# Node rows normalised again by ScalarE inside the gated unit instead of stored by the first phase, with four further edits to the order of work

## The chip, the core and the metric

One core of one Trainium2 chip. The metric is the device time of one execution in microseconds (us). Engines: PE is TensorE's matmul, PEld its weight load, DVE VectorE, ACT ScalarE, POOL GpSimd, SP SyncE, which here issues the plain DMAs.

## The reference

x has 50,000 nodes of 128 floats, and there are 12,500 edges src to dst (sorted by dst). LN is a normalisation of a row to mean 0 and variance 1 without weights. Four layers follow each other:

```python
h = relu(LN(x)); x = x + cheb(cheb(h))            # each: relu(h @ W0 - segsum(norm * h[src], dst) @ W1 + b)
h = relu(LN(x)); x = x + gated(h)                 # messages m = segsum(h[src] @ W_msg.T + b_msg, dst)
    # msg = m + mean(h over all nodes); r, z, n gates of (msg @ w_ih.T, h @ w_hh.T)
    # out = LN((1 - z) * n + z * h) * gamma + beta + m
h = relu(LN(x)); x = x + film(h)                  # segsum(relu(gamma * (h[src] @ W_rel) + beta), dst) + bias + h @ loop_w
h = relu(LN(x)); x = x + segsum(h[src], dst) @ W_neigh.T + b + h @ W_self.T
```

Rows of nodes that no edge points to see only the dense part. The kernel therefore treats all nodes as "node blocks" and recomputes the rows of destinations, and the source rows of edges, in lists of their own.

## The kernel before

A block is 512 rows: 128 partitions x 4 (TPB). There are 98 node blocks, 25 edge blocks (source rows in edge order, names with "s" or "e") and 28 destination blocks of 112 x 4 rows (names with "d"). Intermediate rows lie in HBM: `n_x1`, `n_x2` for nodes, `d_x0`, `d_h1`, `d_x1`, `d_x2`, `d_x3` for destinations, `s_...` for edges, and `n_h2`, `d_h2`, the rows of x after the first layer, normalised and rectified.

Three phases, each its own block of instructions closed by a barrier. First, 0 to 925 us: degrees, a table, the look-up of rows by POOL (L1320), the edges' first convolution s0a, the destinations' d0a, the second convolution s0b and d0b, and beside them FirstNodes ("n", L767), which does both convolutions' dense parts for all node blocks, stores `n_x1`, and normalises the result again (L887 calls L246) for two purposes: the sum over all rows, which PE forms (needed for the mean), and the store of `n_h2` (L806). d0b does the same for its rows (L577, L422, `d_h2`). Second, 925 to 1757 us: s1 makes the messages while the gated unit Gru ("g", L1574) works through 126 items, 98 node and 28 destination blocks. Each item loads h from `n_h2` or `d_h2` and x from `n_x1` or `d_x1`; PE transposes h (turn, L1809), ACT lifts it from PSUM (L1753), PE forms the gates (L1837), ACT applies sigmoid and tanh (L1768, L1775, L1786), PE turns the result back (L1853, L1854), DVE takes the moments, POOL raises the variance to -1/2 (L234), and ACT scales (L1794). Third, 1757 to 2790 us: the film stage f (L1872), the destinations' d2, the edges' s3 and the scatter stage d3, and beside them LastNodes ("n", L2083), which does layers three and four for a node block: k=0 and k=1. For each k: statistics on DVE, normalisation on ACT (apply, four instructions of L246 with a column scale and bias), turn on PE (L2181), lift on ACT (L2161), product on PE, addition on DVE (L2142).

**Order.** Each stage hands every engine a list of (lag, function); `weave` (L28) walks a plan of (stage, place) and calls at place p the functions for block p - lag. What the calls issue on an engine is done there in that order, waiting on semaphores. The plan is made by `woven` (L2276): places of the edge stages stand in a fixed order, and node places are shared out among them by a weight for each (`each`), or by a fixed number (`share`).

**Moments.** `Moments.apply` (L244 and L246) gives four ACTIVATE Relu with scale rstd and bias shift, one for each of a block's four tiles. These columns live in rings (L167).

**Fetch.** Destination rows of x enter by a stage of its own (L1444): POOL gathers four times 112 rows (L1463) into a ring of three blocks, SP stores them as `d_x0`, and d0a loads them (L392, `load`) from there. s0a and d0a share a ring of seven blocks (`e.DX`, tile `a_e_x`); `x_free` (L376) is the wait for a free slot. d0a's places and Fetch's run side by side in the plan. In the third phase the five weights are loaded by a stage `weights` ahead of everything.

Of the kernel before, what the change touches and what calls it, by code (L numbers as in the profile page):

```python
# [12 lines left out]
P = 128  # L13
# [268 lines left out]
class RowStage(Stage):  # L282
# [3 lines left out]
    def __init__(self, w, c, e, name, rows, count, *, before=None, source=None, fetch=None, mend=None, keep=None,  # L286
                 norm=True, extra=None, sums=None, update=None, bias=None, relu=False, out=None,
                 message=None, message_scale=None, message_bias=None, message_out=None, total=None, normed_out=None, scatter=None,
                 scatter_after=None, power=False, source_ready=None, scales=None):
# [5 lines left out]
        self.total, self.normed_out, self.scatter, self.scatter_after, self.power = total, normed_out, scatter, scatter_after, power  # L295
        self.source_ready, self.scales = source_ready, scales
# [25 lines left out]
        if total is not None:  # L322
            self.ln2 = Moments(w, e.ln, f"{name}_ln2", count, rows=rows, tally=e.tally)
            self.normed, self.summed = e.tally("normed", count), e.tally("summed", count)
            self.normed_stored = e.landing("normed_stored", e.DH, count)
# [33 lines left out]
    def finished(self, eng):  # L359

        if self.updates:
            self.stored.wait_all(eng, self.count)
        if self.message is not None:
            self.msg_stored.wait_all(eng, self.count)
        if self.keep is not None:
            self.kept.wait_all(eng, self.count)
        if self.total is not None:
            self.normed_stored.wait_all(eng, self.count)
# [7 lines left out]
    def x_free(self, eng, b):  # L376
        if b >= self.e.DX:
# [4 lines left out]
    def sync(self, sp):  # L382
        e = self.e

        def load(b):
            if self.source_ready is not None:
                self.source_ready(sp, b)
            elif b == 0 and self.before is not None:
# [12 lines left out]
        def load_window(b):  # L401
            if b == 0 and self.source_ready is not None and self.before is not None:
# [17 lines left out]
        def store_normed(b):  # L420
            self.normed.wait(sp, b + 1)
            sp.dma_start(slot_rows(self.normed_out, b, self.rows), e.hn[0:self.rows, b % e.DH]).then_inc(self.normed_stored.of(b), 16)  # L422

# [7 lines left out]
        if self.total is not None:  # L431
            steps.append((self.mult_lag + 4, store_normed))
        return steps + [(self.mult_lag + 2, store)]

    def gpsimd(self, pool):
        nc = self.nc

        def bring(b):
# [3 lines left out]
            else:  # L442
                if b == 0 and self.before is not None:
# [28 lines left out]
    def vector(self, dve):  # L472
# [68 lines left out]

        f, m = self.first, self.mult_lag
        if self.total is not None:
            return [(m + 1, finish), (m + 2, inverse2), (m + 1, statistics2), (m + 2, shifts2), (m + 1, parts2), (m + 1, spreads2),
                    (m + 1, variance2)]
# [11 lines left out]
    def scalar(self, act):  # L557
# [14 lines left out]
        def apply2(b):  # L572
            self.y_ready.wait(act, b + 1)
            if b >= e.DH:
                self.summed.wait(act, b - e.DH + 1)
                self.normed_stored.wait(act, b - e.DH)
# [190 lines left out]
class FirstNodes(Stage):  # L767


    DX, DY, DH, D2, G = 13, 5, 2, 4, 2  # L770

    def __init__(self, w, c, count, source, out, normed_out, total, tail):
        self.w, self.c, self.nc, self.count, self.source, self.out, self.normed_out, self.total, self.tail = (
            w, c, w.nc, count, source, out, normed_out, total, tail)
# [6 lines left out]
        self.loaded, self.stored, self.normed_stored = (  # L781
            w.landing("n_loaded", self.DX), w.landing("n_stored", self.DY), w.landing("n_normed", self.D2))
# [4 lines left out]
    def finished(self, eng):  # L787
        self.stored.wait_all(eng, self.count)
        self.normed_stored.wait_all(eng, self.count)

    def sync(self, sp):
# [12 lines left out]
        def store_normed(b):  # L804
            sp.wait_ge(self.normed, b + 1)
            sp.dma_start(node_rows(self.normed_out, b), self.h2[:, b % self.D2]).then_inc(self.normed_stored.of(b), 16)  # L806

        return [(0, load), (12, store), (15, store_normed)]

    def vector(self, dve):  # L810
# [45 lines left out]
        def shifts2(b):  # L856
            self.ln2.shifts(dve, b)

        return [(11, finish), (2, statistics), (11, statistics2), (2, parts), (11, parts2), (2, spreads), (11, spreads2),
                (2, variance), (11, variance2), (3, inverse), (12, inverse2), (3, shifts), (12, shifts2)]  # L860

    def scalar(self, act):
# [20 lines left out]
        def apply2(b):  # L883
            act.wait_ge(self.y_ready, b + 1)
            if b >= self.D2:
                act.wait_ge(self.summed, b - self.D2 + 1)
                self.normed_stored.wait(act, b - self.D2)  # L887
# [556 lines left out]
class Fetch(Stage):  # L1444


    D = 3

    def __init__(self, w, c, count, table, out, x):
        self.c, self.nc, self.count, self.table, self.out, self.x = c, w.nc, count, table, out, x  # L1450
        self.brought, self.kept = w.landing("fetch_brought", self.D, TPB), w.landing("fetch_kept", self.D)
        self.last_lag = 1

    def finished(self, eng):
        self.kept.wait_all(eng, self.count)

    def gpsimd(self, pool):
        def bring(b):
            if b >= self.D:
                self.kept.wait(pool, b - self.D)  # L1460
            for t in range(TPB):
                i = b * TPB + t
                self.nc.gpsimd.indirect_dma_start(  # L1463
                    out=self.x[0:SIDE, b % self.D, t], out_offset=None, in_=self.table,
                    in_offset=bass.IndirectOffsetOnAxis(ap=self.c.side_row[0:SIDE, i:i + 1], axis=0),
                    bounds_check=self.table.shape[0] - 1, oob_is_err=False).then_inc(self.brought.of(b), 16)
        return [(0, bring)]

    def sync(self, sp):
        def keep(b):  # L1470
            self.brought.wait(sp, b)
            sp.dma_start(slot_rows(self.out, b, SIDE), self.x[0:SIDE, b % self.D]).then_inc(self.kept.of(b), 16)
        return [(1, keep)]


# [1074 lines left out]
```

## Time and profile before

| what | value |
|---|---|
| median of 3 runs | 2791.93 us (2789.8 to 2795.35) |
| the profiled execution | 2791.35 us, span 2789.6 us |
| mean granted TensorE clock | 0.937 of full speed |
| moved by DMA | 488.22 MB, mean 175 GB/s |
| PE / DVE / ACT / POOL busy | 82% / 76% / 64% / 44% |

How to read it: the share of an engine over the span is an average over stages that have different limits, so the busy time is taken stage by stage, then the waits of the stage's engines and single instructions. In a timeline a figure in brackets is how long the engine stood idle before the instruction, with what released it. "issue" is time in which the engine waited for nothing that the profile shows. In the code tiles carry the phase's letter in front: `a_`, `b_`, `c_`; `e_` is the edge and destination stages' tile, `n_` the nodes' and `g_` the gated unit's; `c_arena` holds the tiles of the third phase's edge stages.

### The profile page before, as it was taken

What the parts mean: (1) busy time and instruction counts of PE and PEld (TensorE: products, weight loads), DVE (VectorE), ACT (ScalarE), POOL (GpSimd) and SP (SyncE); (2) the same over time, 40 slices, a digit from 0 to 9 for tenths busy, and PEclk for the clock granted to TensorE, in tenths of its full rate; (3) what the DMA queues carried; (4) which work ended last, traced back from release to release, by engine and by line L of the source; (5) the groups of instructions that cost most, each with busy time, mean ns of one, the idle gap of its engine ahead of it and who ended that gap; (6) DMA issues with size and microseconds to landing.
All of it is one profiled execution on the core that took longest, in us unless ns stands there. A gap on an engine that the chain in (4) does not pass through costs nothing. (4 is left out here: it accounts for less than half of the span.)

```text
span 2789.6 us, 51944 instructions
## 1 busy us (share of the span) xinstructions
PE 2292.2 (82%) x14788; PEld 1871.1 (67%) x14940; DVE 2134.0 (76%) x8343; ACT 1798.3 (64%) x4538; POOL 1240.4 (44%) x1193
## 2 busy tenths in 40 slices
PE   5667877888899588999999998199999998877663
PEld 1356666777789456667777665188999988766663
DVE  9778877674567289998888999488888878887541
ACT  1278887885587477665555666256666668899741
POOL 7767777717500488221111222565444000265176
PEclk8879997998999699999999999599999999999887
DMA  4477768988999655554444443344544339854672
GB/s 122 128 204 214 228 183 240 300 267 253 276 281 294 179 150 169 168 165 126 140 137 136 132 152 114 118 116 122 144 130 131 110 99 283 245 163 137 177 199 67
DMA packets 626103, 488.22 MB, mean 175 GB/s; under 512 B 51242, under 2 KB 514597, under 8 KB 625812
## 3 DMA queue, kind: packets, MB, share of 16 engines
q1 hardware_dynamic: 593044, 453.29, 54.8%
q0 software_dynamic: 32768, 31.53, 5.0%
q8 instruction: 124, 2.03, 0.3%
q14 instruction: 167, 1.37, 0.2%
HBM read 291.59 MB, written 213.95 MB: 181 GB/s over the span
## 5 line engine op out<-in xcount | busy, mean ns | idle before, releaser
L234 POOL TENSOR_TENSOR b_g_ln_rstd<-b_g_ln_var,minus_half 128x4 f32<-128x4 f32 x126 | 155.0, 1230 | 490.0 <-DVE b_g_ln_var L218 490.0
L246 ACT ACTIVATE c_n_hn<-c_n_x,c_n_ln_shift,c_n_ln_rstd 128x128 f32<-128x128 f32 x784 | 326.5, 512 | 0.0
L447 POOL DMA_INDIRECT c_arena<-d_x,at_src x100 | 99.9, 999 | 306.5 <-DMA c_arena<-s_x 280.9
L1794 ACT ACTIVATE b_g_zn<-b_p_y,b_g_ln_rstd 128x128 f32<-128x128 f32 x504 | 144.1, 372 | 102.3 <-POOL b_g_ln_rstd L234 102.2
L447 POOL DMA_INDIRECT b_e_x<-d_x,at_src x100 | 112.0, 1120 | 214.0 <-DMA b_e_x<-s_x 186.6
L1853 PE MATMUL b_p_y<-b_center,b_g_eT 128*128 128x128 f32 x1008 | 198.1, 278 | 6.8 <-DVE b_g_eT L1691 6.8
L1854 PE MATMUL b_p_y<-b_center,b_g_nT 128*128 128x128 f32 x1008 | 195.3, 276 | 0.0
L2181 PE MATMUL c_n_t<-ident,c_n_hn 128*128 128x128 f32 x784 | 120.5, 277 | 91.0 <-ACT c_n_hn L246 47.6
L1775 ACT ACTIVATE b_g_zT<-b_p_z,g_all 128x512 f32<-128x512 f32 x126 | 85.2, 676 | 143.1 <-PE b_p_z L1837 75.2
L2075 PE MATMUL c_p_f<-c_w_w_film,c_arena 128*128 128x256 f32 x800 | 176.8, 379 | 0.0
L1853 PEld LDWEIGHTS b_p_y<-b_center,b_g_eT 128*128 128x128 f32 x1008 | 152.1, 189 | 32.9 <-DVE b_g_eT L1691 29.3
L2161 ACT ACTIVATE c_n_hT<-c_n_t 128x512 f32<-128x512 f32 x196 | 120.4, 614 | 79.4 <-PE c_n_t L2181 79.3
L194 DVE BATCH_NORM_STATS2 c_n_ln_stats<-c_n_x 128x6 f32<-128x128 f32 x784 | 160.8, 278 | 12.1 <-DMA c_n_x<-n_x 11.9
L2075 PEld LDWEIGHTS c_p_f<-c_w_w_film,c_arena 128*128 128x128 f32 x800 | 150.1, 190 | 19.4
L246 ACT ACTIVATE a_n_hn<-a_n_x,a_n_ln_shift,a_n_ln_rstd 128x128 f32<-128x128 f32 x392 | 161.0, 491 | 3.0 <-DVE a_n_ln_shift L240 3.0
L246 ACT ACTIVATE a_n_h<-a_n_y,a_n_ln_shift,a_n_ln_rstd 128x128 f32<-128x128 f32 x392 | 161.0, 489 | 0.0
L2181 PEld LDWEIGHTS c_n_t<-ident,c_n_hn 128*128 128x128 f32 x784 | 90.2, 142 | 100.4 <-issue 97.4
L1978 DVE SCALAR_TENSOR_TENSOR c_arena<-c_arena 128x512 f32<-128x512 int32 x200 | 125.0, 686 | 41.0 <-ACT c_arena L2011 41.0
L1948 POOL DMA_INDIRECT c_arena<-n_x,src_row x100 | 110.0, 1100 | 97.4 <-DVE c_arena L1986 59.7
L1854 PEld LDWEIGHTS b_p_y<-b_center,b_g_nT 128*128 128x128 f32 x1008 | 152.0, 190 | 0.0
L458 POOL DMA_INDIRECT out<-c_arena,write_at x112 | 105.6, 943 | 103.3 <-DVE c_arena L508 71.7
L1957 POOL DMA_INDIRECT c_arena<-d_x,at_src x100 | 106.8, 1068 | 98.5 <-DMA c_arena<-n_x,src_row 75.7
(283 smaller groups left out, 7441.8 us busy)
## 6 DMA issues: line engine op xcount, KB each, us to landing
n_x<-a_n_y SPq DMA_DIRECT2D x98, 256.0 KB, 5.1
n_h<-a_n_h SPq DMA_DIRECT2D x98, 256.0 KB
b_g_h<-n_h SPq DMA_DIRECT2D x98, 256.0 KB, 3.1
b_g_x<-n_x SPq DMA_DIRECT2D x98, 256.0 KB, 3.5
n_x<-b_g_y SPq DMA_DIRECT2D x98, 256.0 KB, 2.0
c_n_x<-n_x SPq DMA_DIRECT2D x98, 256.0 KB, 3.3
a_n_x<-in_x SPq DMA_DIRECT2D x97, 256.0 KB, 4.8
out<-c_n_y SPq DMA_DIRECT2D x97, 256.0 KB, 3.7
```

The lines of the kernel that those rows point to most:

```text
L194: last = self.nc.vector.bn_stats(self.m.stats[0:self.rows, b % self.depth, t], x[:, t])
L234: self.nc.gpsimd.tensor_tensor(self.part(self.m.rstd, b)[:, 0], self.part(self.m.var, b)[:, 0], minus_half[0:self.rows, :], ALU.pow).then_ ...
L246: last = self.nc.scalar.activation(out[:, t], x[:, t], ACT.Relu, bias=self.column(self.m.shift, b, t), scale=self.column(self.m.rstd, b, t))
L447: nc.gpsimd.indirect_dma_start(out=self.x(b)[:, t], out_offset=None, in_=table, in_offset=bass.IndirectOffsetOnAxis(ap=column(b * TPB + t) ...
L1794: last = nc.scalar.activation(self.zn[0:n, i % self.GD, t], self.p_y[i % 2][0:n, t * P:(t + 1) * P], ACT.Copy, scale=self.ln.m.rstd[0:n, i ...
L1853: nc.tensor.matmul(to, self.eT[:, i % self.ED, part], c.center[:, :], start=True, stop=False)
L1854: last = nc.tensor.matmul(to, self.nT[:, i % self.ND, part], c.center[:, :], start=False, stop=True)
L1948: nc.gpsimd.indirect_dma_start(out=self.xs[:, b % self.DX, t], out_offset=None, in_=self.table, in_offset=bass.IndirectOffsetOnAxis(ap=c.s ...
L1978: last = nc.vector.scalar_tensor_tensor(self.hm[k][:, q], self.rel[:, b % self.DR], float(q), self.hT[k][:, b % self.DH], ALU.is_equal, AL ...
L2075: last = nc.tensor.matmul(self.p_f[:, t * 2 * P:(t + 1) * 2 * P], self.hm[1][:, q, t * P:(t + 1) * P], c.weights["w_film"][:, q * 2 * P:(q ...
L2161: nc.scalar.activation(self.hT[k][:, b % self.DH], self.p_t[:, :], ACT.Copy).then_inc(self.hT_ready[k], 1)
L2181: last = nc.tensor.transpose(self.p_t[:, t * P:(t + 1) * P], self.hn[k][:, b % self.DN, t], c.ident[:, :])
```

## The change

Five edits, in the order of the run.

1. `n_h2` and `d_h2` are no longer stored. ACT still normalises for the sums. DVE copies each block's rstd and shift into `c.n_rstd`, `c.n_shift`, `c.d_rstd`, `c.d_shift` (`remember`, two copies for each pair of node blocks and for each destination block). ACT's waits for these stores are gone.
2. Fetch is gone. d0a gathers the rows itself into the common ring and stores them as `d_x0` from there; POOL waits for s0a's release of the slot (`ring_before`).
3. The gated unit loads h from `n_x1` and `d_x1` (the same bytes as before) and ACT normalises it in place, four ACTIVATE for each item at lag 1, last in ACT's list.
4. In the third phase the weights are loaded after four places of f, and the shares of node places are changed there.
5. In the stretch of s3 the second normalisation (k=1) of node blocks at odd places is done by DVE; the lift of LastNodes becomes Relu instead of Copy.

```diff
@@ RowStage
     def x_free(self, eng, b):
+        if b < self.e.DX and self.ring_before is not None:
+            last = max(k for k in range(self.ring_before.count) if k % self.e.DX == b)
+            self.ring_before.norm_ready.wait(eng, last + 1)
...
         def load_window(b):
-            if b == 0 and self.source_ready is not None and self.before is not None:
+            if b == 0 and self.ring_before is not None:
                 self.before.finished(sp)
...
-        if self.total is not None:
-            steps.append((self.mult_lag + 4, store_normed))
...
+        def remember(b):
+            self.ln2.shift_ready.wait(dve, b + 1)
+            nc.vector.tensor_copy(self.remember[0][0:self.rows, b], self.ln2.part(self.ln2.m.rstd, b)[:, 0])
+            nc.vector.tensor_copy(self.remember[1][0:self.rows, b], self.ln2.part(self.ln2.m.shift, b)[:, 0])
...
-                self.normed_stored.wait(act, b - e.DH)
@@ FirstNodes
-        return [(0, load), (12, store), (15, store_normed)]
+        return [(0, load), (12, store)]
...
+        def remember(b):
+            if self.ln2.closes(b):
+                self.ln2.shift_ready.wait(dve, self.ln2.nth(b))
+                first = b // self.G * self.G
+                nc.vector.tensor_copy(c.n_rstd[:, first:b + 1], self.ln2.part(self.ln2.m.rstd, b))
+                nc.vector.tensor_copy(c.n_shift[:, first:b + 1], self.ln2.part(self.ln2.m.shift, b))
...
-                self.normed_stored.wait(act, b - self.D2)
@@ Gru
+        def apply(i):
+            n, (kind, b) = self.rows(i), self.items[i]
+            rstd, shift = (c.n_rstd, c.n_shift) if kind == "n" else (c.d_rstd, c.d_shift)
+            self.h_loaded.wait(act, i)
+            h = self.h[0:n, i % self.HD]
+            for t in range(TPB):
+                last = nc.scalar.activation(h[:, t], h[:, t], ACT.Relu, bias=shift[0:n, b, t:t + 1], scale=rstd[0:n, b, t:t + 1])
+            last.then_inc(s["applied"], 1)
...
-        return [(6, reset), (6, keep), (3, lift_sums), (3, lift), (7, candidate), (10, scale)]
+        return [(6, reset), (6, keep), (3, lift_sums), (3, lift), (7, candidate), (10, scale), (1, apply)]
...
-            self.h_loaded.wait(pe, i)
+            pe.wait_ge(s["applied"], i + 1)
@@ LastNodes
+        def apply(k, b):
+            if (k, b) in self.on_dve:
+                if b >= self.DN:
+                    dve.wait_ge(self.turned[k], b - self.DN + 1)
+                self.lns[k].shift_ready.wait(dve, self.lns[k].nth(b))
+                x, out = self.x(k, b), self.hn[k][:, b % self.DN]
+                for t in range(TPB):
+                    last = nc.vector.tensor_scalar(out[:, t], x[:, t], self.lns[k].column(self.lns[k].m.rstd, b, t),
+                                                   self.lns[k].column(self.lns[k].m.shift, b, t), ALU.mult, ALU.add)
+                last.then_inc(self.by_dve[k], 1)
...
-        return order
+        return order + [(5 + 6 * k, lambda b, k=k: apply(k, b)) for k in range(2)]
...
-            nc.scalar.activation(self.hT[k][:, b % self.DH], self.p_t[:, :], ACT.Copy).then_inc(self.hT_ready[k], 1)
+            nc.scalar.activation(self.hT[k][:, b % self.DH], self.p_t[:, :], ACT.Relu).then_inc(self.hT_ready[k], 1)
@@ first_phase
-        st["fetch"] = Fetch(w, c, D, x, dram.d_x0, e.xr[:, 2:5])
...
-        st["d0a"] = RowStage(w, c, e, "d0a", SIDE, D, before=st["s0a"], source=dram.d_x0, source_ready=st["fetch"].kept.wait,
-                             sums=c.msg, update=W["W1_0"], bias=B["b1"], relu=True, out=dram.d_h1)
+        st["d0a"] = RowStage(w, c, e, "d0a", SIDE, D, before=st["s0a"], ring_before=st["s0a"],
+                             fetch=(x, lambda i: c.side_row[0:SIDE, i:i + 1]), keep=dram.d_x0, sums=c.msg, update=W["W1_0"], bias=B["b1"], relu=True, out=dram.d_h1)
@@ third_phase
-        each = {"weights": 0, "f": 4, "totals4": 8, "d2": 3, "s3": 5, "totals5": 8, "d3": 5}
-        edge = [(name, len(places(name, st[name])), each[name], None) for name in ("weights", "f", "totals4", "d2", "s3", "totals5", "d3")]
+        each = {"f": 4, "totals4": 8, "d2": 3, "s3": 5, "totals5": 8, "d3": 5}
+        edge = [("f", 4, None, 0.75), ("weights", 1, None, 0), ("f", 1, None, 4), ("f", len(places("f", st["f"])) - 5, each["f"], None)]
+        edge += [(name, len(places(name, st[name])), each[name], None) for name in ("totals4", "d2", "s3", "totals5", "d3")]
         plan = woven(edge, len(places("n", st["n"])), "n", "totals5")
+        stretch = [i for name, i in plan[plan.index(("s3", 0)):plan.index(("totals5", 0))] if name == "n"]
+        st["n"].on_dve = {(1, i - 11) for i in stretch if i % 2 == 1 and 0 <= i - 11 < N}
```

## Rows read from the trace of the kernel before

**Rows 1.** The page: busy us (share of the span) and instructions of each engine.

```profile
PE 2292.2 (82%) x14788; PEld 1871.1 (67%) x14940; DVE 2134.0 (76%) x8343; ACT 1798.3 (64%) x4538; POOL 1240.4 (44%) x1193
```

**Rows 2.** Windows: from:to us, length, engines' busy us (instructions), PEclk, DMA share, GB/s.

```profile
476.00:612.00 136.00, 112.40 (x865) 99.44 (x877) 95.22 (x495) 111.46 (x299) 67.58 (x69) 0.99 0.99 282
612.00:750.00 138.00, 111.73 (x796) 99.77 (x807) 74.70 (x283) 76.68 (x187) 99.21 (x100) 0.91 0.92 273
800.00:900.00 100.00, 97.04 (x815) 92.01 (x824) 72.00 (x364) 78.17 (x211) 0.00 (x0) 0.99 1.11 289
...
1300.00:1400.00 100.00, 100.00 (x556) 71.45 (x555) 87.29 (x237) 58.84 (x135) 19.17 (x16) 1.00 0.46 140
1600.00:1700.00 100.00, 100.00 (x510) 62.48 (x509) 97.93 (x277) 67.94 (x155) 26.41 (x20) 1.00 0.48 154
```

**Rows 3.** Lines of `L392`, d0a's loads on SP; timeline of the first gather of `L1463`.

```profile
L392 SPq DMA_DIRECT2D a_e_x<-d_x x28: 321/492/1268, 445.3 to 578.4; - x28
...
DMA to landing us min/median/max: 4.5/5.6/7.1
...
418.49 1.00 POOL L1463 DMA_INDIRECT a_e_xr<-in_x,a_side_row  x1 [0.30 <-issue]
```

**Rows 4.** Timeline of DVE, 596 to 614; group of `L506`; waits of PE, 475 to 612.

```profile
613.67 0.69 DVE L506 TENSOR_SCALAR a_e_y<-a_e_p_y 112x512 f32<-112x512 f32 x1 [3.75 <-PE a_e_p_y L633]
...
L506 DVE TENSOR_SCALAR a_e_y<-a_e_p_y x27: 683/691/693, 477.1 to 609.2; 112x512 f32<-112x512 f32 x27
...
PE a_e_p_y L626 <- DMA a_e_window<-msg: 8.3, 7, 2.2
```

**Rows 5.** DMA issues of the page; DMA queue, 800 to 900; waits, 885 to 926.

```profile
n_h<-a_n_h SPq DMA_DIRECT2D x98, 256.0 KB
...
q1 hardware_dynamic: 50434, 28.78, 110.7%
...
ACT a_e_hn L246 <- DMA d_h<-a_e_hn: 5.8, 4, 2.0
```

**Rows 6.** Timeline of s1, ACT and then POOL: start, us, instruction [idle before it].

```profile
1103.47 1.14 ACT L1794 ACTIVATE b_g_zn<-b_p_y,b_g_ln_rstd 128x128 f32<-128x128 f32 x4 [2.20 <-POOL b_g_ln_rstd L234]
...
1103.61 1.20 POOL L447 DMA_INDIRECT b_e_x<-d_x,at_src  x1 [0.18 <-issue]
1105.12 1.48 POOL L447 DMA_INDIRECT b_e_x<-d_x,at_src  x1 [0.30 <-issue]
```

**Rows 7.** Timeline of ACT where only node items are left.

```profile
1660.31 1.14 ACT L1794 ACTIVATE b_g_zn<-b_p_y,b_g_ln_rstd 128x128 f32<-128x128 f32 x4 [0.91 <-POOL b_g_ln_rstd L234]
...
1662.75 0.69 ACT L1775 ACTIVATE b_g_zT<-b_p_z,g_all 128x512 f32<-128x512 f32 x1 [0.72 <-PE b_p_z L1837]
```

**Rows 8.** s3, 2427 to 2590: its window, DVE's `L201`, POOL's gathers, ACT's timeline.

```profile
2427.00:2590.00 163.00, 115.98 (x898) 105.69 (x910) 128.09 (x687) 160.98 (x433) 93.04 (x94) 0.99 0.50 148
...
L201 DVE TENSOR_TENSOR c_e_ln_diff<-c_e_ln_stats 128x4 f32<-128x4 f32 x25 | 4.3, 171 | 0.0
...
L447 POOL DMA_INDIRECT c_arena<-d_x,at_src x84 | 84.0, 1000 | 46.1 <-DMA c_arena<-s_x 24.5 <-issue 21.6
...
2499.78 1.73 ACT L246 ACTIVATE c_n_hn<-c_n_x,c_n_ln_shift,c_n_ln_rstd 128x128 f32<-128x128 f32 x4
2501.32 0.68 ACT L2161 ACTIVATE c_n_hT<-c_n_t 128x512 f32<-128x512 f32 x1
```

**Rows 9.** Lines of single operations: a scaled tile on DVE, Relu, Copy on ACT.

```profile
L1547 DVE TENSOR_SCALAR b_center<-ident x1: 227/227/227, 926.8 to 926.8; 128x128 f32<-128x128 f32 x1
...
L2029 ACT ACTIVATE c_arena<-c_arena 128x512 f32<-128x512 f32 x25 | 15.6, 623 | 0.0
...
L2023 ACT ACTIVATE c_arena<-c_p_m 128x512 f32<-128x512 f32 x25 | 14.9, 598 | 2.2
```

**Rows 10.** Waits at the start of the third phase, 1757 to 1822; POOL's film gathers.

```profile
DVE c_f_ln_stats L194 <- DMA c_arena<-d_x,at_src: 22.4, 3, 10.6
...
L1957 POOL DMA_INDIRECT c_arena<-d_x,at_src x100 | 106.8, 1068 | 98.5 <-DMA c_arena<-n_x,src_row 75.7
```

## What the change will do to the time, worked out before it ran

> **What bounds the kernel now.** I read the page first: no engine is full over the span (PE 82%, DVE 76%, ACT 64%), so the slices say nothing until the stages are taken apart [rows 1]. All sums below are made against the profiled execution, 2791.35 us with a span of 2789.6; it lies 0.6 us under the median, 2791.93, so the two can be used alike.
>
> Then the busy time by stretch [rows 2]. In the first phase d0a (476 to 612) keeps PE, ACT and the DMA engines all 80 to 99% busy and none full. s0b (612 to 750) has POOL with 100 gathers, 99.2 us busy, which with 0.3 us of issue after each is 129 of 138: POOL's. In d0b (800 to 900) PE has 97.0 of 100 and the DMA share is 1.11. In the gated phase DVE or PE is the full one: PE 100.0 at 1300, PE 100.0 and DVE 97.9 at 1600, while ACT has 58.8 and 67.9. In s1, up to 1180, the items go at the pace of POOL's queue (below). In s3 (2427 to 2590) ACT is busy 161 of 163 us and DVE 128 [rows 8]. Last, waits and single instructions, at their terms.
>
> **Term 1, d0a gathers its own rows: -12 us.** Today POOL brings the rows into a small ring (L1463), SP stores them and SP loads them again, 28 loads of 224 KB [rows 3]. The change drops the load; the store stays, and POOL issues at d0a's place, behind the release of a ring slot by s0a. A gather takes 0.98 us with 0.30 between, 5.14 for a block of four. POOL began at 418.5: it can fill the seven slots of the ring by 454.6, then stands until d0a's first normalisation frees one (I put this at 464, after s0a's last blocks), and needs 21 x 5.14 = 108 more: 572, and about 2 to land. The last load of today was issued at 578.4 and took 5.8 more, 584 [rows 3]; the last y came at 613.7, 29.5 later. 574 + 29.5 = 603.5, 10 us sooner; the y's came in pairs, with DVE waiting up to 4.0 us for PE, and PE waiting 8.3 for message windows [rows 4]; 28 x 224 KB = 6.3 MB less traffic frees some 2 of these. So 12. Bounds: 4, if the ring frees 8 us later; 18, if the pace falls from (613.7 - 477.1)/27 = 5.06 to 4.4, near PE's own 112.4 us of work in 136. SP's queue gets shorter; POOL's holds nothing else here, and s0b's gathers come behind it as before.
>
> **Term 2, the stores of the normalised rows go: -4.** 98 stores of 256 KB and 28 of 224 KB, 31 MB [rows 5]. Only d0b (750 to 918) is near a DMA bound, 28.8 MB and 110.7% per 100 us; about 10 MB of the stores fall into its 168 us, the 28 of destinations (6.3 MB) and by the plan's shares some 15 of node blocks (3.8). But PE is 97% busy there, so at most 3 of 100 us are free: 5 us, of which I take 3; and ACT's waits for d_h stores at the phase's end, 5.8 us in 4 [rows 5], give 1 on the path, since PE's sums queue behind. Lower bound 0. Upper bound 14, if late windows stretch PE's busy time and the 10 MB cost their share: 110.7% of 168 us carries 48 MB, so 10 are 35 us of transfer, and I let 40% of it count. Added there: 98 + 56 tensor_copy on DVE of at most 32 elements. A small DVE operation takes 0.17 [rows 8]: 154 x 0.17 = 26 us of DVE over 800, in stretches where it is 54 to 72% busy [rows 2]: 0, and 2 if one lies in the last block's chain.
>
> **Term 3, 504 ACTIVATEs in the gated unit: +2.** Four of them occupy ACT 1.54 us (their spacing, 2499.78 to 2501.32 [rows 8]); 126 x 1.54 = 194 us of new ACT work. The bytes loaded are the same. In the 25 places of s1 the period is 7.82 us, ACT is busy 5.62 and stands 2.20 before the scale, waiting for POOL's power [rows 6]: 5.62 + 1.54 = 7.16, fits. In the d/n pairs PE is full and ACT idle 41%: fits. In the nodes-only part the period is 5.14, and ACT's gaps are 0.91 and 0.72 [rows 7]: 67.94 us of work over 100/5.14 places is 3.5, and 3.5 + 1.54 = 5.04 fits by a tenth. There the new instructions stand between the scale and the next reset in ACT's queue, PE's turn waits for them, and DVE's 97.9% behind. I take 2: start-up of one item (load, then ACT, then turn). Bounds 0 and +12, the latter 31 places x 0.4.
>
> The trace prices four of these ACTIVATEs at 1.54. The Trainium skill (ScalarE: Activation LUTs, What ACT_TABLE_LOAD costs) states that every function costs the same and that a pointer scale or bias costs more than an immediate. By the first half term 5's lifts, Copy turned to Relu, would cost nothing, and the sum would be 2 lower; the rows have 623 against 598 ns [rows 9], though the Relu there reads SBUF and the Copy PSUM.
>
> **Term 4, start and shares of the third phase: -6.** The five weight loads (2.3 us of SP's queue) move behind four f places, so POOL's and SP's first loads go out earlier and the nodes' first. DVE's f statistics wait 22.4 us in 3 for the gathers [rows 10], which POOL paces, and no move helps these. From the loads 2 us; from 11 instead of 9 node places before the tenth f place and 45, 20, 37 places instead of 46, 20, 38 in the stages, one place less in s3 at 6.6 us, given back in part in the f stage. I put 4 on that. Bounds 0 (the head is POOL's) and -14 (two places). Late weights would stop PE's first f block: but the four places ahead of them on POOL are of eight gathers each, at least 4 x 8 x 1.07 = 34 us less what SP runs ahead, and a load takes some 6.
>
> **Term 5, s3: -18.** Of the 37 node places in this part each odd one gives its second normalisation to DVE, 16 where a block is left; 163 us (2427 to 2590) hold 26 node blocks, hence 13 of them: 13 x 1.54 = 20 us off the engine that is full. Three more lie behind: 2. The lift as Relu adds 0.03 (rows 623 against 598) x 72 = 2. Net 20 of 163; 163 us at 6.6 are 24.7 places, which would then go at 5.8. Who is next? DVE: 128.1 us [rows 8] plus 13 x 4 x 0.23 = 12 are 5.7 a place, so it is as good as level with ACT; POOL: 4 x 1.30 = 5.2. With two engines at their limit some waits stay, 2 us of the 20: 18. The TENSOR_SCALAR of 128x128 is shown at 0.227 without column operands [rows 9]; bounds 0.17 (a small operation) and 0.69 (a whole 112x512 one from PSUM, rows 4). At the upper DVE stands at 128.1 + 36 = 164 us, and nothing is gained. I take 0.23 for its equal shape. Bounds of the term: -25 (all 16 and a free lift) and 0.
>
> Sum: -12 - 4 + 2 - 6 - 18 = -38; 2791.35 - 38 = 2753.
>
> **Rivals.** *The gated unit turns slower.* Its in-order ACT can't use the gap at the scale, because the rows wait for POOL's power either way and the apply is queued behind it. The place gets up to 1.54 longer in s1's 25 places and the 31 of nodes alone (1600 to 1757 at 5.14): 56 x 1.54 = 86, and 2751 + 86 = 2837, where 2751 is the forecast without its +2. It decides once ACT's chain per place, 5.04 now, passes 5.14; above 0.75 us more per place over these 56 the whole gain is gone. For: 0.1 us of room. Against: the apply's data are loaded long before, and the gaps of 2.20 and 0.91 are waits for POOL, into which work queued earlier slides. 0.08.
>
> *Only part of it is on the path.* In s3 the gathers stretch: at 1103 to 1106 two gathers took 1.20 and 1.48 us [rows 6] against the 1.00 of s3's [rows 8]. At 1.48 + 0.30 each, POOL would need 7.1 a place, more than today's 6.6; with half of them so, 6.2 (25 x 0.4 less), and term 5 is about -8. With term 1 at its lower bound of 4 and term 4 at 0 that is -14: 2777. The Trainium skill (GPSIMD Engine Reference, Key points) states that GpSimd and VectorE share their SBUF interfaces, with contention where the VectorE instruction has two SBUF inputs or a 2-port mode; by it the new DVE work could do this. Today's s3 gathers keep 1.00 beside a DVE busy 79%. 0.22.
>
> *More: the first phase is bound by DMA.* Then the 10 MB of d0b give 14 there instead of 4, and d0a 18: -54, 2737. For: the share of 1.11. Against: PE's 97. 0.17.
>
> *The savings lie beside the path* (POOL in d0a, DVE in s3, the head): 2790. 0.03.
>
> **How the numbers follow.** The forecast has 0.50: 2753, its own range 2740 to 2770. 0.2% (5.6 us) is what a measurement of this kernel can tell. Faster: 0.50 + 0.17 + 0.19 of the second rival = 0.86; same 0.03 + 0.03 = 0.06; slower 0.08. The range 2728 to 2785 leaves out the first rival, the last, and edges of 0.04 and 0.03.
>
> **What would show it.** d0a's y(27) near 602 and no wait of PE for windows; s0b's first gather 12 earlier, at the same 100 x 1.3; first phase ending at 909. The gated phase still 831 to 843 long, with the wait of ACT for POOL's power smaller by about 100 of its 102 us, and PE's turn not waiting. In s3 ACT still near full, period 5.8, gathers at 1.00. Wrong, if the gated phase grows by over 15, if the new TENSOR_SCALAR takes over 0.6, or if d0a's y stay at 5.08 from a later start.

## The result, and the profile of the changed kernel

The changed kernel takes 2765.08 us (2756.89 to 2767.07 in four runs) against 2793.64 for the kernel before on the same chip: a ratio of 0.9891, 95% interval 0.9865 to 0.9917. Run again later beside others it came out at 0.9896 (0.9862 to 0.993). The forecast was 2753 in a range of 2728 to 2785; the kernel is faster, as forecast, but by 28.6 us and not by 38.

The page of the changed kernel, as [rows 1] of the one before, with the line of bytes:

```profile
span 2763.3 us, 52485 instructions
...
PE 2293.1 (83%) x14940; PEld 1866.2 (68%) x14940; DVE 2158.5 (78%) x8561; ACT 1950.3 (71%) x4978; POOL 1242.9 (45%) x1193
...
DMA packets 586011, 449.70 MB, mean 163 GB/s; under 512 B 48779, under 2 KB 487046, under 8 KB 585717
```

ACT has 152 us more work in a span 26 us shorter, and 38.5 MB less are moved (488.22 before). PE's busy time is the same within 1 us. So the span shrank because the same work stands closer together, and the stages say where. The windows of the changed kernel, over nearly the same stretches as in [rows 2] and [rows 8]:

```profile
476.00:606.00 130.00, 110.87 (x874) 97.37 (x872) 93.90 (x498) 111.69 (x300) 69.62 (x72) 1.00 0.80 222
800.00:900.00 100.00, 98.47 (x847) 93.43 (x845) 75.20 (x417) 78.97 (x214) 0.00 (x0) 1.00 0.82 222
...
1600.00:1700.00 100.00, 97.14 (x511) 65.03 (x511) 97.93 (x276) 95.67 (x234) 26.65 (x20) 1.00 0.47 150
...
2417.00:2565.00 148.00, 113.27 (x891) 103.46 (x892) 137.04 (x726) 138.20 (x370) 94.33 (x95) 0.99 0.55 160
```

Three things are to be seen. The DMA share of d0a and d0b is down from 0.99 and 1.11 to 0.80 and 0.82 (d0a's share before was 1.02 between 476 and 606). In the gated phase, at 1600, ACT has gone from 67.9 to 95.7 of 100 while DVE is at 97.93 to the digit as before. In s3 ACT is no longer full (93%), and DVE has come up to the same 93%.

A trace can be cut at events that both kernels have. I use four: the reduction in Table (L1210), since everything ahead of it is setup, whose length varied between 131.7 and 138.2 us over the thirteen traces of this document; the first instruction of the second phase (`b_center`); the last output of the gated unit (the last `b_g_y`); the end of the span. In the changed kernel:

```profile
L1210 DVE TENSOR_REDUCE a_e_y<-a_e_window x1: 676/676/676, 137.2 to 137.2; 128x1 f32<-128x512 f32 x1
L1515 DVE TENSOR_SCALAR b_center<-ident x1: 227/227/227, 915.4 to 915.4; 128x128 f32<-128x128 f32 x1
L1708 DVE TENSOR_TENSOR b_g_y<-b_g_zn,b_g_x x126: 679/684/693, 993.3 to 1743.0; 128x512 f32<-128x512 f32 x98, 112x512 f32<-112x512 f32 x28
```

| stretch, us | before | changed | kernels with this stretch as changed |
|---|---|---|---|
| first phase, L1210 to `b_center` | 792.1 | 778.2 | 780.7, mean of 8 (778.2 to 783.4) |
| second phase, to the last `b_g_y` | 826.7 | 827.6 | 827.3, mean of 10 (826.5 to 828.2) |
| third phase, to the end of the span | 1036.1 | 1020.3 | 1019.9, mean of 8 (1017.9 to 1021.1) |

So -11.5, +0.6 and -16.2: -27 in all, where the measured medians have 28.6. The spread in the last column is what one trace of a stretch can tell: 1 to 3 us to either side.

### The profile page after: what moved, and what is told of

It reads as the page before. It is cut to its first block and busy times, and to the rows that moved or that the text cites. A ratio compares the mean times of both kernels' runs of the same rounds, so it can differ in the third digit from the quotient of the medians.

```text
span 2763.3 us, 52485 instructions
## 1 busy us (share of the span) xinstructions
PE 2293.1 (83%) x14940; PEld 1866.2 (68%) x14940; DVE 2158.5 (78%) x8561; ACT 1950.3 (71%) x4978; POOL 1242.9 (45%) x1193
## 5 line engine op out<-in xcount | busy, mean ns | idle before, releaser
L246 ACT ACTIVATE c_n_hn<-c_n_x,c_n_ln_shift,c_n_ln_rstd 128x128 f32<-128x128 f32 x720 | 296.0, 490 | 1.7 <-DVE c_n_ln_shift L240 1.7
L1771 ACT ACTIVATE b_g_zn<-b_p_y,b_g_ln_rstd 128x128 f32<-128x128 f32 x504 | 143.9, 374 | 61.6 <-POOL b_g_ln_rstd L234 61.6
L1722 ACT ACTIVATE b_g_h<-b_g_h,n_shift,n_rstd 128x128 f32<-128x128 f32 x392 | 162.2, 507 | 12.5 <-DMA b_g_h<-n_x 12.5
L194 DVE BATCH_NORM_STATS2 c_n_ln_stats<-c_n_x 128x6 f32<-128x128 f32 x784 | 160.8, 279 | 11.4 <-DMA c_n_x<-n_x 11.2
```

The lines of the kernel that those rows point to most:

```text
L194: last = self.nc.vector.bn_stats(self.m.stats[0:self.rows, b % self.depth, t], x[:, t])
L246: last = self.nc.scalar.activation(out[:, t], x[:, t], ACT.Relu, bias=self.column(self.m.shift, b, t), scale=self.column(self.m.rstd, b, t))
L1722: last = nc.scalar.activation(h[:, t], h[:, t], ACT.Relu, bias=shift[0:n, b, t:t + 1], scale=rstd[0:n, b, t:t + 1])
```

## The experiments

Each is an edit of the changed kernel. Ratios are to the kernel before, on the same chip.

**e1: no normalisation on DVE in s3.**

```diff
-        st["n"].on_dve = {(1, i - 11) for i in stretch if i % 2 == 1 and 0 <= i - 11 < N}
+        st["n"].on_dve = set()
```

> The changed kernel with an empty set of DVE normalisations: all k=1 normalisations are ACT's again, the lift stays Relu, the shares stay as changed. Between the first and the last product with W_neigh (2454.9 to 2587.2 in the changed kernel, 132.3 us; 149.2 before) the two traces differ by 16.9 us. Theory A: the DVE normalisations gave it, 13 blocks x 1.54 us off ACT; then this stretch is back at 147 to 149 and the kernel 15 to 18 us slower than the changed one, near 2781. Theory B: a part came from one node place less in s3 (two normalisations of 1.54 and two lifts of 0.5, 4 us); then the stretch is 145 and the kernel 12 to 13 us slower, 2777. Theory C: it came from elsewhere (lighter DMA, PE): stretch 135, 2768. The mean duration of the lift L2152 stays 594 to 614 ns whichever.

Measured: 2777.12 us, ratio 0.9962 (0.9949 to 0.9976). The third phase takes 1035.7 us, the stretch of W_neigh products 148.1. One line for each kernel, before, changed, e1:

```profile
L641 PE MATMUL c_p_m<-c_w_W_neigh,c_arena x104: 275/275/275, 2464.7 to 2613.9; 128*128 128x128 f32 x104
```

```profile
L640 PE MATMUL c_p_m<-c_w_W_neigh,c_arena x104: 275/275/276, 2454.9 to 2587.2; 128*128 128x128 f32 x104
```

```profile
L640 PE MATMUL c_p_m<-c_w_W_neigh,c_arena x104: 275/275/275, 2452.3 to 2600.4; 128*128 128x128 f32 x104
```

Theory A holds: without the 16 blocks on DVE the stretch is back within 1.1 us, and 15.8 us of the stretch are theirs. The Relu in place of the Copy stayed in this kernel, and its mean over the third phase shows its price, since e1 has as much work on ACT there as the kernel before. The page's group before and in e1:

```profile
L2161 ACT ACTIVATE c_n_hT<-c_n_t 128x512 f32<-128x512 f32 x196 | 120.4, 614 | 79.4 <-PE c_n_t L2181 79.3
```

```profile
L2152 ACT ACTIVATE c_n_hT<-c_n_t 128x512 f32<-128x512 f32 x196 | 120.1, 613 | 83.8 <-PE c_n_t L2178 83.7
```

613 ns against 614: nothing. The third phase of e1, 1035.7 us, is also within 0.4 us of the one before (1036.1), though it has the new order and shares.

**e2: the third phase's old order and shares.** The two lines of `each` and `edge` as before, the weights first.

> The changed kernel with the weights loaded first and the node places shared as before in the third phase. My forecast gave this part 6 us. The two traces give none: from POOL's first gather to the last film output it is 530.4 us before and 531.2 after, though PE's first film product starts 2 us earlier. Theory A: it is worth nothing, since what the head gains is spent on node places put into the film stage, which is PE's: this kernel within 3 us of the changed one. Theory B: fewer node places in s3 are worth 4 us there: 2769. Theory C: the old order is the better one, as PE's first transpose waits 23 us for the last weight in the changed kernel: 2760 or less.

Measured: 2768.43 us, ratio 0.9924 (0.9908 to 0.9941); third phase 1023.1 us, against 1019.9 with the changed plan. The W_neigh stretch is 133.5 instead of 132.3; in the nine traces with the changed third phase or only its weights moved it lies between 131.9 and 132.4, so 1.2 us of it are the plan's. By the traces the plan gives 3 us in the whole phase, between theories A and B; the timed runs, with 0.3% of interval, can't confirm so little.

**e12: new shares, weights at the head.**

```diff
-        edge = [("f", 4, None, 0.75), ("weights", 1, None, 0), ("f", 1, None, 4), ...
+        edge = [("weights", 1, None, 0), ("f", 4, None, 0.75), ("f", 1, None, 4), ...
```

> The changed kernel with its new shares of node places, but the weights loaded at the head of the third phase as before. With the old shares and the old position the third phase, from the last output of the gated unit to the end, takes 1023.1 us, changed 1020.3. Theory A: the position is worth next to nothing, since PE's first film product hangs on POOL's gathers: 1020 to 1021. Theory B: the later position lets the first loads out 2 us sooner: 1022 to 1023. Theory C: it costs, since PE's first transpose waits 23 us for the last weight: 1018 or less.

Measured: 2765.51 us, ratio 0.9895 (0.987 to 0.992), third phase 1019.6 us. Theory A: the place of the weights is worth nothing that a trace can tell. The 3 us, if they are real, are the shares'.

**e3: the fetch stage back; e4: the stores back; e9: both; e10: the stores, and the fetch's bytes without its detour.** In e3 the class Fetch, its places in the plan and d0a's arguments are as before. In e4 `store_normed` of both stages and ACT's waits for it are as before, and nothing reads what is stored. e10 adds to e4:

```diff
+        def load_dead(b):
+            if b >= 3:
+                self.dead_loaded.wait(sp, b - 3)
+            sp.dma_start(self.e.xr[0:self.rows, 2 + b % 3], slot_rows(self.dead, b, self.rows)).then_inc(self.dead_loaded.of(b), 16)
```

> The changed kernel with the separate fetch stage back: POOL gathers into a small ring, SP stores and loads 28 x 224 KB for d0a. The stores of normalised rows stay away. Last output of d0a: 613.7 before, 605.5 in the changed kernel. Theory A: the gain is the detour's own latency and traffic (start of d0a 3.4 us earlier, pace 4.88 us instead of 5.06): this kernel has it at 612 to 614 and is 7 to 9 us slower than the changed one, 2773. Theory B: the gain is the lighter DMA from the stores of n_h2 that are gone (share 0.99 down to 0.80 in 476 to 606): last output at 607, at most 2 us slower, 2767.

> The changed kernel with the 98 + 28 stores of the normalised rows and ACT's waits for them back; nothing reads them, everything else as changed. DMA share of d0b (800 to 900) should go from 0.82 back to about 1.1. Theory A: PE bounds d0b, the stores are hidden but for ACT's waits at the end of the phase: 3 to 4 us slower, 2768, and d0a's last output at 605 to 607. Theory B: DMA bounds the first phase: 8 us or more slower, with d0a's last output back at 610 or later and d0b stretched.

> The changed kernel with both back that were put back singly before: the separate fetch stage and the 126 stores of normalised rows with ACT's waits. Counted from the table's reduction (L1210), the second phase starts 792.1 us later before the change and 778.2, 781.6 and 779.8 later in three traces with the first phase as changed (mean 779.9); 781.3 with the fetch alone, 782.1 with the stores alone, so +1.4 and +2.2 of the 12.2. Theory A: the two aren't additive, since either by itself leaves the DMA engines room and only both fill them in d0a and d0b: this kernel starts the second phase at 790 to 793, 10 us or more behind the changed one. Theory B: they add, and what is left of the 12 comes from elsewhere in the first phase: 783 to 785.

> The changed kernel with the 126 stores of normalised rows back and, beside d0a, 28 loads of 224 KB of other data on SP's queue that nothing reads: the bytes of the fetch stage's loads without its detour (POOL still gathers straight into d0a's ring). From the table's reduction to the start of the second phase it is 779.9 us with neither, 782.1 with the stores, 790.5 with stores and fetch stage. Theory A: the 8.4 us between the last two are traffic, the DMA engines being full in d0a: here 788 to 791. Theory B: they are the detour itself, whose store and load are slower when the stores of node rows stand ahead of them in SP's queue: here 782 to 784.

Three marks in each trace, in us from L1210: s0a's last store (`s_h`), d0a's last store (`d_h`), and `b_center`. The pace is the time between d0a's outputs, first to last over 27.

| kernel | s0a's last store | d0a's pace | d0a's last store | `b_center` | ratio (95%) |
|---|---|---|---|---|---|
| first phase as changed, mean of 8 (ratio: the changed kernel's) | 301.6 (300.5 to 305.0) | 4.88 | 470.2 | 780.7 | 0.9891 (0.9865 to 0.9917) |
| e3, fetch | 300.9 | 5.03 | 474.5 | 781.3 | 0.9929 (0.9912 to 0.9945) |
| e4, stores | 301.5 | 4.88 | 469.9 | 782.1 | 0.9912 (0.9895 to 0.9928) |
| e10, stores and 28 dead loads | 304.8 | 4.88 | 473.1 | 788.4 | 0.9906 (0.9881 to 0.9932) |
| e9, fetch and stores | 301.9 | 5.17 | 478.4 | 790.5 | 0.9955 (0.9938 to 0.9972) |
| before | 305.9 | 5.06 | 479.7 | 792.1 | 1 |

The window of d0a in e4, e3, e10, e9 and the kernel before, in this order; the DMA share is the last but one figure:

```profile
476.00:606.00 130.00, 110.92 (x870) 97.52 (x871) 93.89 (x498) 109.88 (x295) 66.15 (x68) 1.00 0.83 242
```

```profile
476.00:606.00 130.00, 110.13 (x840) 96.59 (x839) 91.17 (x484) 107.86 (x290) 63.14 (x65) 0.97 0.93 256
```

```profile
476.00:606.00 130.00, 109.42 (x854) 96.84 (x866) 93.86 (x498) 111.73 (x301) 69.24 (x71) 1.00 0.98 282
```

```profile
476.00:606.00 130.00, 105.62 (x800) 93.09 (x811) 92.08 (x491) 105.45 (x285) 68.19 (x70) 0.97 1.02 285
```

```profile
476.00:606.00 130.00, 106.78 (x822) 94.36 (x832) 91.40 (x478) 108.29 (x291) 67.58 (x69) 0.99 1.02 291
```

In the first phase e3 costs 0.6 us and e4 1.4, both within what one trace can tell; e9 costs 9.8. So theory A of e9 is right in its number. Its reason, DMA engines that only both edits together fill, is not what the traces show. Four things speak against it.

First, the pace. d0a goes at 4.88 us (4.88 to 4.89) in all ten traces without the fetch stage, whether the DMA share is 0.80 or, in e10, 0.98. It is slower in the three that have the fetch stage, and one of them, e3, has a smaller share (0.93) than e10. A small part may be the clock's: the granted clock is 0.97 in e3 and e9, 0.99 before and 1.00 in e4 and e10.

Second, the waits. With the fetch stage PE waits for message windows in d0a and DVE for the loads of rows; in e10, e4 and the changed kernel the profile shows no wait of PE or DVE for a DMA from 476 to 606. Such lines of e9, and PE's in e3:

```profile
PE a_e_p_y L636 <- DMA a_e_window<-msg: 10.6, 9, 2.9
DVE a_e_ln_stats L194 <- DMA a_e_x<-d_x: 7.3, 5, 2.2
```

```profile
PE a_e_p_y L625 <- DMA a_e_window<-msg: 4.1, 3, 2.2
```

Third, SP's own queue between 440 and 580 shows where the windows are held up. They are issued by SP, in order behind the fetch stage's stores, and each of these stores waits there until POOL's gather has landed. The first line is the kernel before, the second e9, the third e3:

```profile
SPq L1472 <- DMA a_e_xr<-in_x,a_side_row: 35.8, 15, 5.2
```

```profile
SPq L1490 <- DMA a_e_xr<-in_x,a_side_row: 38.8, 17, 5.3
```

```profile
SPq L1472 <- DMA a_e_xr<-in_x,a_side_row: 48.7, 18, 5.6
```

In e10 SP issues as many stores and loads beside d0a, and its queue waits for no gather there; its largest wait is for PE, 15.8 us in 15. This order of waits is read from the traces; no run here moves the windows ahead of the fetch stage's stores.

Fourth, e10's dead loads are issued from 441.0 to 560.3, behind s0a's last store and ahead of d0a's:

```profile
L424 SPq DMA_DIRECT2D s_h<-a_e_y x25: 360/572/1916, 199.8 to 437.2; - x25
L436 SPq DMA_DIRECT2D a_e_xr<-in_x x28: 349/500/1580, 441.0 to 560.3; - x28
L424 SPq DMA_DIRECT2D d_h<-a_e_y x28: 304/321/613, 474.0 to 605.5; - x28
```

Of the 6.3 us that e10 is behind e4 at `b_center`, 3.3 are there at s0a's last store (437.2 us), before the first dead load, and 3.1 come after d0a's last store (605.5), behind the last. From s0a's last store to d0a's it takes 168.3 us, e4 168.4. So e10 does not bear out theory A, though its 788.4 lies in the range of that theory, and theory B (the detour itself) is right for d0a though the number is not. One of the eight traces with the first phase as changed, e8's, has the 305.0 too. The timed runs point the same way: e9 lies above e10, 0.9955 against 0.9906, with intervals that just don't touch.

Between the last stores of s0a and d0a the fetch stage alone costs 5.0 us (e3, 173.6 against 168.6), and with the stores beside it 7.9 (e9, 176.5). That the stores cost nothing there alone (e4) and 2.9 on top of the fetch stage rests on one trace each. e4's 1.4 us are less than theory A's 3 to 4, and far from theory B's 8. e3 is a half miss: d0a ends 4.3 us later, but s0b and d0b give it back, and the loss that I expected at the end isn't there in the trace. The ratios of e3 and e4 lie above the changed kernel's by 11 and 6 us, more than their traces show. The changed kernel was not timed beside them, so how large their effect is stays open below 10 us.

In d0b the stores cost little by themselves. e4's window:

```profile
800.00:900.00 100.00, 97.64 (x823) 92.67 (x822) 72.65 (x405) 75.99 (x207) 0.00 (x0) 0.98 1.13 294
```

A DMA share of 1.13 stands beside a PE of 97.6%, 0.82 beside 98.5%: PE set the pace either way.

**e5: two further ACTIVATEs for each item of the gated unit.**

```diff
+            if i >= 1:
+                act.wait_ge(s["junked"], 2 * i)
+            for t in range(2):
+                nc.scalar.activation(self.junk[0:n, t], c.ident[0:n, :], ACT.Relu, bias=shift[0:n, b, t:t + 1],
+                                     scale=rstd[0:n, b, t:t + 1]).then_inc(s["junked"], 1)
```

> The changed kernel with two further ACTIVATEs in each item of the gated unit (of a constant tile, into tiles that nothing reads, behind the apply): 2 x 0.385 = 0.77 us of ACT work for each of 126 items, 97 us in all. Where only nodes are left ACT's waits for POOL are down to 0.23 us of a 5.13 us place. Theory A: ACT has no room left there and 0.6 of each 0.77 shows, 31 x 0.55 = 17, plus 25 x 0.1 = 3 in s1 and none in the pairs: second phase 20 us longer (827.6 to 847), kernel 2785. Theory B: work still slides into other gaps (DVE or PE bound): under 5 us longer. Theory C: it costs all of it everywhere: 97 us longer.

Measured: 2782.9 us, ratio 0.9957 (0.994 to 0.9974); second phase 843.0 us, +15.7. Theory A, a little less than its 20. The wait in the edit is for ACT's own two of the item before. Its window and PE's waits where only nodes are left:

```profile
1600.00:1700.00 100.00, 89.57 (x469) 60.98 (x468) 92.96 (x255) 100.00 (x254) 25.00 (x18) 1.00 0.43 142
```

```profile
PE b_p_t L1792 <- ACT b_g_hT L1736: 10.4, 18, 0.6
```

ACT is full, and PE's turn now waits for ACT. 504 added ACTIVATEs cost 0.6 us; the next 252 cost 15.7. They are paid where only nodes are left, 5.54 us a place instead of 5.13:

```profile
1642.88 1.50 ACT L1777 ACTIVATE b_g_zn<-b_p_y,b_g_ln_rstd 128x128 f32<-128x128 f32 x4
1648.42 1.53 ACT L1777 ACTIVATE b_g_zn<-b_p_y,b_g_ln_rstd 128x128 f32<-128x128 f32 x4
```

In s1 the place takes 7.83 us, as good as in the changed kernel (7.82).

**e8: the gated unit's normalisation on DVE.** Four TENSOR_SCALAR (multiply, add) with rstd and shift as columns, last in DVE's list at lag 1, and the lift as Relu.

> The changed kernel with the gated unit's normalisation on DVE instead of ACT: four TENSOR_SCALAR (multiply, add) for each item, last in DVE's list at lag 1, and the lift of hT from PSUM as Relu. DVE gets 126 x 1.16 = 146 us. Theory A: DVE is the bound of the gated unit, so it costs 0.45 x 25 in s1 (7.1 of 7.82 busy now), 0.7 x 28 in the pairs, 1.0 x 35 where nodes are left: second phase 66 us longer, 893, kernel near 2830. Theory B: DVE's busy share is made of waits for memory ports or of others, and it costs under 20.

Measured: 2834.8 us, ratio 1.0147 (1.013 to 1.0164); second phase 895.6 us, +68.3. Theory A to within 3 us (66 expected).

```profile
1600.00:1700.00 100.00, 86.52 (x428) 52.72 (x427) 98.35 (x292) 57.71 (x128) 16.69 (x16) 1.00 0.38 125
```

DVE is at 98%, as it was, while ACT falls to 58%: about half of the 146 us added to the full engine show in the time, against 0.6 of the 194 us on ACT.

**e7: all second normalisations of the s3 stretch on DVE.**

```diff
-        st["n"].on_dve = {(1, i - 11) for i in stretch if i % 2 == 1 and 0 <= i - 11 < N}
+        st["n"].on_dve = {(1, i - 11) for i in stretch if 0 <= i - 11 < N}
```

> The changed kernel with every second normalisation of the s3 stretch on DVE, not those of odd places alone, about twice as many. One block of it takes DVE 4 x 0.29 = 1.16 us (15.1 us for 52, in the changed kernel's trace) and ACT 1.54 less. DVE is busy 137 of 148 us there now, 5.4 of 5.85 us a place. Theory A: DVE becomes the bound at 5.4 + 0.6 = 6.0 us a place: the stretch from first to last W_neigh product goes from 132.3 to 136 or more, kernel 3 to 6 us slower than the changed one. Theory B: ACT was still the only bound (93% busy) and it gains: stretch 125 or less, 2757.

Measured: 2769.07 us, ratio 0.9915 (0.9898 to 0.9931). The stretch of W_neigh products is 135.4 us, +3.1; the third phase is 1026.9, +7.

```profile
2440.00:2560.00 120.00, 93.30 (x717) 85.26 (x726) 116.10 (x605) 100.17 (x264) 74.64 (x75) 0.97 0.54 160
```

DVE is at 97% and ACT at 83%. Theory A, with the stretch just under the 136 that I had put as its lower end; the other 4 of the 7 us lie outside this stretch, and no run says why. The half that the change moves lies nearer to the balance.

**e11: the changed kernel once more**, unaltered.

> The changed kernel once more, unaltered, beside the others on one chip, since its first interval is 14 us wide. Expected: ratio 0.990 to 0.992 to the kernel before, 2764 to 2768; stretches as in its first trace within 1.5 us (third phase from the gated unit's last output 1020.3, second phase 827.6).

Measured: 2765.57 us, ratio 0.9896 (0.9862 to 0.993); stretches 782.0, 827.2 and 1021.1. As expected, but for the first phase, 3.8 us longer than in its first trace: the spread of the table above.

No kernel of these is clearly faster than the changed one; e4 and e12 lie with it.

## Why the forecast was right, and where it was too large

**Term 5 (s3), -18: right in mechanism, 2 us too large.** e1 gives -15.8 for the stretch. ACT and DVE share the bound at 93% each, as forecast, and the period is 132.3/149.2 x 6.6 = 5.85 us (5.8 forecast). Two prices in it were mis-sized. For the new instruction I took 0.23 from the only row of that shape without column operands; the trace has 0.357 each and 0.29 between starts:

```profile
L2123 DVE TENSOR_SCALAR c_n_hn<-c_n_x,c_n_ln_rstd,c_n_ln_shift 128x128 f32<-128x128 f32 x52 | 15.1, 357 | 0.0
```

That is 52 x 0.06 = 3 us more on DVE. The 2 us for Relu in place of Copy were wrong the other way: 613 against 614 ns. Without them the term would have been -20, and DVE's 3 us would account for most of the 4 that are then missing; no run separates them. The sentence of the Trainium skill (ScalarE: Activation LUTs, What ACT_TABLE_LOAD costs) that every function costs the same held, and my row, a Relu that reads SBUF against a Copy that reads PSUM, was the wrong one to compare.

**Term 3 (gated unit), +2: right in mechanism, 1.4 us too high.** 194 us of ACT work cost 0.6, which is within the spread of a trace. The timeline of ACT where only nodes are left, with [rows 7] for the same place before:

```profile
1649.74 1.14 ACT L1771 ACTIVATE b_g_zn<-b_p_y,b_g_ln_rstd 128x128 f32<-128x128 f32 x4 [0.23 <-POOL b_g_ln_rstd L234]
1650.75 1.65 ACT L1722 ACTIVATE b_g_h<-b_g_h,n_shift,n_rstd 128x128 f32<-128x128 f32 x4
1652.29 0.68 ACT L1745 ACTIVATE b_g_rT<-b_p_r,g_all 128x512 f32<-128x512 f32 x1
1652.86 0.69 ACT L1752 ACTIVATE b_g_zT<-b_p_z,g_all 128x512 f32<-128x512 f32 x1
...
1654.87 1.14 ACT L1771 ACTIVATE b_g_zn<-b_p_y,b_g_ln_rstd 128x128 f32<-128x128 f32 x4 [0.23 <-POOL b_g_ln_rstd L234]
```

The wait for POOL's power went from 0.91 to 0.23, the wait for PE's z from 0.72 to none, and the place still takes 5.13 us. 0.91 + 0.72 - 0.23 = 1.40 of the 1.54 slid into gaps. Not all of the wait is used up: over the phase 61.6 of 102.2 us are left, since in s1 the scale still waits 0.90 of 7.82; my "smaller by about 100" was too much. e5 shows that the room was nearly used up. It also brings about the first rival, ACT as the bound, with 0.77 us more in each place. The rival's price was too high: it counted 56 places, and in e5 the 25 of s1 don't lengthen (7.83 us), so that 15.7 us came of it and not 56 x 0.77 = 43.

**Terms 1 and 2 (first phase), -16: -11.5, in part for another reason and in part by luck.** Term 1's sum of lead times was wrong in its steps. I had POOL's last gather at 572, landed at 574, and 29.5 us from there to the last output. Its rows and those of the stores in the changed kernel:

```profile
L442 POOL DMA_INDIRECT a_e_x<-in_x,a_side_row x112: 973/977/1230, 419.1 to 566.3; - x112
```

```profile
L416 SPq DMA_DIRECT2D d_h<-a_e_y x28: 304/320/1267, 474.7 to 606.2; - x28
```

The last gather starts at 566.3, just as before (565.2), and 39 us pass until the last output. So POOL's lead wasn't the limit. By the marks of the table the 11.4 us fall into three parts.

From s0a's last store to d0a's it takes 168.6 us instead of 173.8: -5.2. This is term 1's, and it is the pace, from 5.06 to 4.88 us, of which I had 4.4 to 5.06 as bounds and "PE waiting 8.3 for message windows" as the sign. PE no longer waits for windows, as forecast. But I had put 10 of the 12 us down to POOL's lead and 2 to 6.3 MB less traffic. e10, with these bytes back, keeps the pace of 4.88. So it is neither, but the fetch stage's detour itself, by the rows above its place in SP's queue.

From d0a's last store to `b_center` it takes 310.5 instead of 312.4: -1.9. With e4's +1.4 for the whole phase this is term 2, whose argument that PE bounds d0b held, at half of its 4 us.

Up to s0a's last store it takes 301.6 instead of 305.9: -4.3. No term of the forecast has it, and neither e3 (300.9) nor e9 (301.9) brings it back. e8 (305.0) and e10 (304.8) have it without the fetch stage, so it may be the chance of one execution. Without it the two terms together gave 7, not 16.

My rival of a first phase bound by DMA (0.17) didn't come about: a share of 0.98 in d0a (e10) left its pace alone, one of 1.13 in d0b (e4) cost 1.4.

**Term 4, -6: -3 at most.** The place of the weights gives nothing (e12), where I had put 2 us. The first film product starts 66.0 us after the last `b_g_y`, and with the weights at the head 66.6. PE's first transpose now waits 23 us for the last weight, but in e12 it waits 26.1 us for ACT's normalised block instead:

```profile
PE c_n_t L2178 <- DMA c_w_W_self<-in_W_self: 23.0, 1, 23.0
```

```profile
PE c_n_t L2178 <- ACT c_n_hn L246: 26.1, 1, 26.1
```

For one node place less in s3 I had 4 us. In the stretch of W_neigh products the shares give 1.2 of them (e2). The other 2 of e2's 3.2 us lie elsewhere, mostly between the last film product and the first with W_neigh: 179.6 us in e2, 177.0 changed, but 177.2 before, with the same plan as e2. So they are not shown to be the plan's.

In sum: terms 1 and 2 were 4.5 too large. Terms 4 and 5 were forecast at -24 and the third phase gave -16.2, so 7.8 too large. In the W_neigh stretch, undone singly, they show 15.8 and 1.2, together the 17 us by which the stretch is shorter (149.2 to 132.3); over the whole phase they show 15.8 and 3.2, and the 3 beyond 16.2 are within the spread of a third phase. Term 3's +2 was 1.4 too much. 38 - 4.5 - 7.8 + 1.4 = 27, the traces' sum. That the forecast came so near owes 4.3 us to the stretch ahead of d0a, which it didn't foresee.

## What to carry to other kernels

An engine that idles a third of the time can take new work for nothing, but only up to the period of the stage: count busy time plus new work for each place (here 0.6 us for the first 194 us of work, 15.7 for the next 97). When a transfer is taken out of a full stretch, ask which waits it put into an in-order queue, and not only how many bytes it moved: the same bytes without those waits left the pace at 4.88 us, the fetch stage made it 5.03, and 5.17 with the stores beside it. When a dummy load is to stand for traffic, look whether the time that it seems to cost lies where it runs. Where work is moved from a full engine to a less full one, move it until both are level and no further.

## What was not expected

A TENSOR_SCALAR of 128x128 with two column operands took 0.357 us where one without took 0.227 [rows 9]. POOL's gathers in s3 kept their 996 ns beside it (1000 before [rows 8]), though DVE went from 79% to 93% busy:

```profile
L442 POOL DMA_INDIRECT c_arena<-d_x,at_src x95 | 94.6, 996 | 41.5 <-issue 24.7 <-DMA c_arena<-s_x 16.8
```

The rival built on the gathers' stretching didn't come about. The rule cited beside it (the Trainium skill, GPSIMD Engine Reference, Key points) speaks of VectorE instructions with two SBUF inputs or in a 2-port mode; whether the new one is either, no run here shows. And the setup ahead of L1210 varied by 6.5 us from one trace to the next, by 2.7 in two of the same kernel, more than term 4 or term 2: without a common mark the two first phases would have compared as -11.4 by absolute time against -13.9 from the mark.
